# The tail of the first product in a spiking MLP: last tiles chunk by chunk, early statistics, unit loads between stores

## The diff under test

The last three tiles instead of the last two end together. Their chunks 0 to 3 run tile by tile, their chunks 4 to 11 in turn over the three tiles. During tiles 9 to 11 the statistics of tiles 0 to 8 are aggregated for every chunk into one triplet (count, mean, count times variance) that takes the place of the last of these tiles' triplets; the final aggregation reads this one and those of tiles 9 to 15. The unit loads are issued at ten fixed places between the stores. The input spikes of tile 15 are made during the end jobs. Roots, affine settings, scaling and unit spikes have new places, counted from the last job of their pair of chunks (`FINAL`). Products of the parameters that don't depend on statistics are made once beforehand, and the rsqrt step has one operation fewer. Loads of residual 1 and unit 11 swap places.

```diff
@@ -29,7 +29,8 @@
 STAGES = 4
 UNITS = 6
 RESIDS = 3
-LAST = G - 2
+LAST = G - 3
+EARLY = LAST - 4
 
 
 def pair_of(s):
@@ -37,8 +38,16 @@
     return (s + G - XRING) % G
 
 
-JOBS = [(s, m) for s in range(LAST) for m in range(HC)] + [(s, m) for m in range(HC) for s in range(LAST, G)]
+ENDS = G - LAST
+JOBS = [(s, m) for s in range(LAST) for m in range(HC)]
+JOBS += [(s, m) for s in range(LAST, G) for m in range(4)]
+JOBS += [(s, m) for m in range(4, HC) for s in range(LAST, G)]
+END_JOBS = ENDS * HC
 JOB = {sm: j for j, sm in enumerate(JOBS)}
+
+FINAL = [max(i for i in range(END_JOBS) if JOBS[LAST * HC + i][1] // 2 == q) for q in range(HP)]
+
+UNIT_LOADS = {7: 0, 9: 1, 13: 2, 16: 3, 19: 4, 22: 5, 25: 6, 28: 7, 31: 8, 34: 9}
 
 
 def spiking_mlp(nc, x, fc1_w, fc1_b, fc1_gamma, fc1_beta, fc2_w, fc2_b, fc2_gamma, fc2_beta, out):
@@ -58,7 +67,8 @@
         affine1 = sb("affine1", [P, G, 2 * T * KC], F32)
         par1 = sb("par1", [P, 3, HC], F32)
         par2 = sb("par2", [P, 3, KC], F32)
-        scale1 = sb("scale1", [P, 3, HC], F32)
+        scale1 = sb("scale1", [P, 2, HC], F32)
+        fixed = sb("fixed", [P, 4, HC], F32)
         scale2 = sb("scale2", [P, 2, KC], F32)
         affine2 = sb("affine2", [P, 2, HC], F32)
         tiny = sb("tiny", [P, 12, HC], F32)
@@ -81,6 +91,7 @@
         o += KC * H // 2
         over_w1 = o
         h_stats = mem[:, o:o + HC * G * T * 6].rearrange("p (m s v) -> p m s v", m=HC, v=6)
+        h_triplets = h_stats.rearrange("p m s (e v) -> p m (s e) v", v=3)
         o += HC * G * T * 6
         spikes1 = mem[:, o:o + SPIKE_RING * SPIKES].bitcast(F8).rearrange("p (r k n) -> p r k n", r=SPIKE_RING, k=KC)
         o += SPIKE_RING * SPIKES
@@ -139,6 +150,7 @@
         g1_done = sem("g1_done")
         g1_read = sem("g1_read")
         h_counted = sem("h_counted")
+        early_part = sem("early_part")
         h_stored = [sem(f"h_stored{r}") for r in range(STAGES)]
         affine2_ready = sem("affine2_ready")
         h_loaded = [sem(f"h_loaded{r}") for r in range(UNITS)]
@@ -214,23 +226,18 @@
                     store_hidden(JOB[s, m])
                     if m == 8:
                         reload(s + 1 + XRING)
-            for q in range(HP):
-                for j in range(LAST * HC + 4 * q, LAST * HC + 4 * q + 4):
-                    store_hidden(j)
-                if q == 0:
-                    for u in range(UNITS):
-                        load_hidden(u)
-                if q >= 3:
-                    load_hidden(UNITS + q - 3)
-            load_hidden(UNITS + 3)
+            for i in range(END_JOBS):
+                store_hidden(LAST * HC + i)
+                if i in UNIT_LOADS:
+                    load_hidden(UNIT_LOADS[i])
 
             sp.wait_ge(affine2_ready, HP)
             for r in range(STAGES):
                 sp.wait_ge(h_stored[r], 16 * len(JOBS) // STAGES)
             load_resid(0)
             load_hidden(UNITS + 4)
+            load_resid(1)
             load_hidden(UNITS + 5)
-            load_resid(1)
             load_resid(2)
             for n in range(1, G):
                 load_hidden((n + 1) * HP)
@@ -322,18 +329,18 @@
             def affine2_root(q):
                 root(2 + q, tiny[:, 3, 2 * q:2 * q + 2], tiny[:, 2, 2 * q:2 * q + 2])
 
-            for q in range(HP):
-                j = LAST * HC + 4 * q
-                keep_hidden(j)
-                if q > 0:
-                    affine2_root(q - 1)
-                keep_hidden(j + 1)
-                keep_hidden(j + 2)
-                if q > 0:
-                    scale_hidden(q - 1, 0)
-                keep_hidden(j + 3)
-                if q > 0:
-                    scale_hidden(q - 1, 1)
+            for i in range(END_JOBS):
+                keep_hidden(LAST * HC + i)
+                if i < T * KC // 2:
+                    normalise(G - 1, 2 * i)
+                    normalise(G - 1, 2 * i + 1)
+                for q in range(HP):
+                    if i == FINAL[q] + 2:
+                        affine2_root(q)
+                    if i == FINAL[q] + 3:
+                        scale_hidden(q, 0)
+                    if i == FINAL[q] + 4:
+                        scale_hidden(q, 1)
             affine2_root(HP - 1)
             for i in range(2):
                 scale_hidden(HP - 1, i)
@@ -403,10 +410,9 @@
             def newton_rsqrt(dst, var, tmp, n):
                 dve.wait_ge(root_out, n)
                 link(dve.reciprocal(dst, dst))
-                link(dve.tensor_tensor(tmp, dst, dst, ALU.mult))
+                link(dve.scalar_tensor_tensor(out=tmp, in0=dst, scalar=-0.5, in1=dst, op0=ALU.mult, op1=ALU.mult))
                 link(dve.tensor_tensor(tmp, tmp, var, ALU.mult))
-                link(dve.tensor_scalar(tmp, tmp, -0.5, 1.5, ALU.mult, ALU.add))
-                link(dve.tensor_tensor(dst, dst, tmp, ALU.mult))
+                link(dve.scalar_tensor_tensor(out=dst, in0=tmp, scalar=1.5, in1=dst, op0=ALU.add, op1=ALU.mult))
 
             sums = psum[:, GN_BANK, 0:G * T]
             dve.wait_ge(gn_sums, 2)
@@ -454,7 +460,12 @@
             dve.sem_inc(affine1_ready, 1)
 
             inv = scale1[:, 1, :]
-            link(dve.tensor_tensor(scale1[:, 2, :], inv, inv, ALU.mult))
+            bias, gamma, beta = par1[:, 0, :], par1[:, 1, :], par1[:, 2, :]
+            inv_squared, gain, inv_gain, offset = (fixed[:, i, :] for i in range(4))
+            link(dve.tensor_tensor(inv_squared, inv, inv, ALU.mult))
+            link(dve.tensor_scalar(gain, gamma, 1.0 / TAU, None, ALU.mult))
+            link(dve.tensor_tensor(inv_gain, gain, inv, ALU.mult))
+            link(dve.tensor_scalar(offset, beta, 1.0 / TAU, None, ALU.mult))
 
             HALF = KC * N
             LIF1_OPS = 2 * PAIR * (T - 1)
@@ -498,9 +509,22 @@
             for i in range(LIF1_OPS):
                 lif1(0, i)
             fire1(0)
+            def gather_early(m):
+
+                late = h_triplets[:, m, 8 * EARLY - 1, :]
+                link(dve.bn_aggr(h_moments[:, m, :], h_triplets[:, m, 0:8 * EARLY, :].rearrange("p s v -> p (s v)")))
+                dve.memset(late[:, 0:1], float(EARLY * TN)).then_inc(early_part, 1)
+                dve.tensor_copy(late[:, 1:2], h_moments[:, m, 0:1]).then_inc(early_part, 1)
+                dve.tensor_scalar(late[:, 2:3], h_moments[:, m, 1:2], float(EARLY * TN), None, ALU.mult
+                                  ).then_inc(early_part, 1)
+
             for s in range(LAST - 1):
                 for m in range(HC):
                     count_hidden(JOB[s, m])
+                    if s >= EARLY and m % 3 == 2:
+                        if s == EARLY and m == 2:
+                            dve.wait_ge(h_counted, EARLY * HC)
+                        gather_early((s - EARLY) * 4 + m // 3)
                     if m < LIF1_OPS // 2:
                         lif1(s + 1, 2 * m)
                         lif1(s + 1, 2 * m + 1)
@@ -550,14 +574,13 @@
                 dve.tensor_scalar(spikes2[n % 2][:, 2 * q:2 * q + 2, :], hid[:, u % UNITS, :, :], 1.0, None, ALU.is_ge,
                                   saturate=False).then_inc(spikes2_ready, 1)
 
-            t2, t3, t4, t5 = (tiny[:, i, :] for i in (2, 3, 4, 5))
-            bias, gamma, beta = par1[:, 0, :], par1[:, 1, :], par1[:, 2, :]
+            t2, t3, t4, t5, t6 = (tiny[:, i, :] for i in (2, 3, 4, 5, 6))
 
             def moments(q):
                 at = slice(2 * q, 2 * q + 2)
                 for m in range(2 * q, 2 * q + 2):
-                    link(dve.bn_aggr(h_moments[:, m, :], h_stats[:, m, :, :].rearrange("p s v -> p (s v)")))
-                link(dve.tensor_tensor(t2[:, at], h_moments[:, at, 1], scale1[:, 2, at], ALU.mult))
+                    link(dve.bn_aggr(h_moments[:, m, :], h_triplets[:, m, 8 * EARLY - 1:, :].rearrange("p s v -> p (s v)")))
+                link(dve.tensor_tensor(t2[:, at], h_moments[:, at, 1], inv_squared[:, at], ALU.mult))
                 link(dve.tensor_scalar(t2[:, at], t2[:, at], EPS, None, ALU.add))
                 dve.sem_inc(root_in, 1)
                 link(dve.tensor_tensor(t5[:, at], h_moments[:, at, 0], inv[:, at], ALU.mult))
@@ -567,36 +590,33 @@
             def set_affine2(q):
                 at = slice(2 * q, 2 * q + 2)
                 newton_rsqrt(t3[:, at], t2[:, at], t4[:, at], 3 + q)
-                link(dve.tensor_tensor(t3[:, at], t3[:, at], gamma[:, at], ALU.mult))
-                link(dve.scalar_tensor_tensor(out=affine2[:, 0, at], in0=inv[:, at], scalar=1.0 / TAU, in1=t3[:, at],
-                                              op0=ALU.mult, op1=ALU.mult))
-                link(dve.tensor_tensor(t5[:, at], t5[:, at], t3[:, at], ALU.mult))
-                link(dve.tensor_tensor(t5[:, at], t5[:, at], beta[:, at], ALU.add))
-                link(dve.tensor_scalar(affine2[:, 1, at], t5[:, at], 1.0 / TAU, None, ALU.mult))
+                link(dve.tensor_tensor(affine2[:, 0, at], t3[:, at], inv_gain[:, at], ALU.mult))
```

(44 more changed lines are left out.)

## The program it belongs to

```python
def lif(x_seq):                    # over T, state v from 0
    v = v + (x - v) / 1.5
    s = (v >= 1); v = v * (1 - s)
def batchnorm(x, gamma, beta):     # mean and variance over T, B, N, per channel
    return gamma * (x - mean) * rsqrt(var + 1e-5) + beta

y = group_norm(x, 16)
h = lif(batchnorm(y, fc2_gamma, fc2_beta))
h = einsum('tbcn,hc->tbhn', h, fc1_w) + fc1_b          # H = 1536
h = lif(batchnorm(h, fc1_gamma, fc1_beta))
out = x + einsum('tbhn,ch->tbcn', h, fc2_w) + fc2_b
```

## Where the time went without the edit

| what | value |
| --- | --- |
| median of 3 runs | 1769.72 us (1769.47 to 1770.41) |
| the profiled execution | 1769.78 us, its span 1768.0 us |
| TensorE busy (matmul) | 1571.1 us, 89% |
| VectorE busy | 1469.4 us, 83% |
| ScalarE busy | 817.3 us, 46% |
| mean granted TensorE clock | 0.962 of full |
| HBM traffic | 259 GB/s over the span |

### Profiler output for the unedited kernel

The page is one execution under the profiler, slowest core; times in us unless marked ns, Lnnn a source line. Parts: engine busy times, 40 slices in busy tenths (PEclk is TensorE's granted clock), DMA queues, the critical chain, the costliest instruction groups (busy, mean ns, idle before and its releaser), DMA issues.

```text
span 1768.0 us, 22831 instructions
## 1 busy us (share of the span) xinstructions
PE 1571.1 (89%) x9300; PEld 908.1 (51%) x9300; DVE 1469.4 (83%) x2051; ACT 817.3 (46%) x691; POOL 21.4 (1%) x28
## 2 busy tenths in 40 slices
PE   0304999999999999999789799999999999999998
PEld 0202555555555555555445455555555555555555
DVE  5996777777776777779599999999999999999994
ACT  1504555555555555554343645444455445444440
POOL 0400000000000000000000000000000000000000
PEclk9656999999999999999998899999999999999999
DMA  9972666666666666445856877777877877777841
GB/s 325 367 287 107 256 257 250 236 240 241 255 255 255 255 255 255 201 203 203 350 210 237 310 296 286 285 278 293 308 279 283 314 292 291 284 275 297 302 154 55
DMA packets 125929, 459.02 MB, mean 260 GB/s; under 512 B 13568, under 2 KB 15104, under 8 KB 125696
## 3 DMA queue, kind: packets, MB, share of 16 engines
q1 hardware_dynamic: 119040, 452.82, 66.8%
q10 hardware_dynamic: 6784, 4.74, 0.8%
HBM read 264.85 MB, written 192.68 MB: 259 GB/s over the span
## 4 chain that ended last, share of the span: by engine, by line
PE 64%; DVE 30%; issue 3%; DMA 2%; ACT 1%; DVEq 0%; ACTq 0%
PE psum L692 39%; PE psum L709 24%; DVE x_mem L538 7%; DVE lif_state L535 7%; DVE spikes_mem L380 5%; DVE spikes_mem L550 2%; DVE mem L494 2%; DVE mem L550 2%; DVE mem L608 2%; DMA h_spill<-mem 1%; DMA mem<-in_L_conv_fc_w 1%; DVE h_moments L559 1%; DVE tiny L365 1%; DVE tiny L364 1%; ACT x_mem L290 0%
## 5 line engine op out<-in xcount | busy, mean ns | idle before, releaser
L692 PE MATMUL psum<-mem 128*128 128x392 fp8e4 x4608 | 777.2, 330 | 43.1 <-DVE mem L486 22.7
L692 PEld LDWEIGHTS psum<-mem 128*128 128x128 f16 x4608 | 448.2, 97 | 371.8 <-issue 53.6
L494 DVE BATCH_NORM_STATS2 mem<-mem 128x6 f32<-128x392 f32 x768 | 378.3, 555 | 208.8 <-ACT mem L299 208.5
L306 ACT ACTIVATE x_mem<-x_mem,affine 128x1568 f32<-128x1568 f32 x192 | 314.8, 1686 | 371.0 <-DMA x_mem<-h_spill 361.8
L299 ACT ACTIVATE mem<-psum 128x1568 f32<-128x1568 f32 x192 | 283.2, 1476 | 367.5 <-PE psum L692 353.5
L535 DVE SCALAR_TENSOR_TENSOR lif_state<-x_mem 128x784 f32<-128x784 f32 x288 | 267.4, 966 | 1.1 <-DVE affine L575 0.7
L538 DVE SCALAR_TENSOR_TENSOR x_mem<-lif_state,x_mem 128x784 f32<-128x784 f32 x288 | 267.5, 967 | 0.6
L709 PE MATMUL psum<-spikes_mem,w_hi 128*128 128x392 fp8e4 x1152 | 239.6, 330 | 22.4 <-DVE spikes_mem L550 22.4
L709 PE MATMUL psum<-mem,w_hi 128*128 128x392 fp8e4 x1152 | 244.4, 328 | 12.6 <-DVE mem L550 12.6
L709 PE MATMUL psum<-mem,w_lo 128*128 128x392 fp8e4 x1152 | 244.2, 328 | 0.0
L709 PE MATMUL psum<-spikes_mem,w_lo 128*128 128x392 fp8e4 x1152 | 239.1, 329 | 0.0
(11 more groups left out here) (83 smaller groups left out, 280.1 us busy)
## 6 DMA issues: line engine op xcount, KB each, us to landing
h_spill<-mem SPq DMA_DIRECT2D x192, 784.0 KB, 3.4
x_mem<-h_spill SPq DMA_DIRECT2D x96, 1568.0 KB, 8.4
x_mem<-in_x SPq DMA_DIRECT2D x112, 588.0 KB, 8.2
mem<-in_x SPq DMA_DIRECT2D x64, 588.0 KB, 11.3
out<-mem SPq DMA_DIRECT2D x64, 588.0 KB, 5.2
mem<-in_L_conv_fc_w ACTq DMA_DIRECT2D x2, 2304.0 KB, 19.9
par<-in_L_conv_fc_b ACTq DMA_DIRECT2D x1, 1.5 KB, 20.4
par<-in_L_conv_fc_gamma ACTq DMA_DIRECT2D x1, 1.5 KB, 20.3
```

The lines of the kernel that those rows point to most:

```text
L306: act.activation(hid[:, u % UNITS, i, :], hid[:, u % UNITS, i, :], ACT.Identity, scale=affine2[:, 0, m:m + 1], bias=affine2[:, 1, m:m + 1] ...
L494: ins = dve.bn_stats(h_stats[:, m, s * T + t, :], stage[:, j % STAGES, t * PN:(t + 1) * PN])
L692: ins = pe.matmul(halves[:, j % 2, t, :], w[:, k, m * P:(m + 1) * P], spikes1[:, s % SPIKE_RING, k, t * PN:(t + 1) * PN], start=(n == 0), ...
```

## Timing with the edit

Run time went down by 1.6%.

The kernel after takes 1741.24 us (median, 1740.42 to 1741.97) against 1769.6 us: a ratio of 0.984, 95% interval 0.9824 to 0.9855. That is 28.4 us less. Further executions of the kernel before, taken beside the experiments on two chips, have medians of 1770.76 and 1770.26 us, so a comparison of an experiment with the 1741.24 us of the kernel after is uncertain by about 1 us. Where the traces allow it, the moment at which the second product takes over (the handover) is compared as well.

The account below looks back on a forecast made before the run. TensorE bounds the early tiles, VectorE the stretch after a late store. Tile 13 from 787 us, its thirteenth job near 840 plus 4, then 118 us of VectorE to 963: fixed rhythm 26 us earlier, 1744 us, within 1735 to 1756.

Parts of the forecast that it names:

- a fixed rhythm: Second product, after 988.94 us: untouched by the change, so the gain is how much earlier that point comes, 26 us.
- TensorE's loss: From about 856 us TensorE is not fully busy: late store of 25.49 us, then VectorE the limit, then 11.4 us waiting.
- the earlier start: Start of the end group: the delayed store is that of the 17th job, so tile 13 starts near 787 us.
- The estimate for 171 values: End aggregations on VectorE: twelve of 1.88 us fall to 0.85 us each, 12 us off the limiting engine.
- The work moved to tiles 9 to 11: Tiles 9 to 11: the other part of the aggregations goes where VectorE has slack; no size given.
- The thirteenth job of the last three tiles: Counted from tile 13's start: reaches VectorE near 840 us, plus 4 us added.
- 118 us of VectorE's work and waits: From the thirteenth job to 963 us: VectorE's statistics, units, aggregations, affine settings and waits take 118 us.
- the 4 us added for the late spikes of tile 15: Before the thirteenth job: tile 15's membrane updates wait for normalisations placed a job later, 4 us.
- 7 us of waits: VectorE's stretch to 963 us: waits for roots, scaling and copies, about 7 us.
- The statistics and the six units: VectorE's stretch to 963 us: 24 counts of about 1.88 (45 us) and six units of about 7.4 us (44).
- five affine settings: VectorE's stretch to 963 us: the prediction counted six affine settings, 11 us.
- The feared counter-effect: End jobs: about 330 GB/s asked, stores late, in-order waits stall every job by a microsecond, 1775 us; slower 0.05.

## Review

### Why the prediction was right

28.4 us were gained where 26 were forecast (1741.24 against 1744 us), and for the reason given: the second product has a fixed rhythm, and only the moment at which it can begin moved, from 988.94 to 960.65 us in the chains of waits.

- **The main cause.** Before the change a stall, made by six loads of spilled hidden values (units) in one burst, held up the last 16 jobs of the first product, and from there VectorE was the limit (93.90 of 100 us busy, TensorE 78.58). Three parts of the change shorten that stretch and nearly add up. Alone in the kernel before, the spread loads gave 10.2 us, the early aggregation 8.4, the third end tile with the new places and formulas 11.5. Each taken back alone from the kernel after, they cost 8.7, 10.9 and 8.0 us by the median times, and 9.3, 10.9 and 7.0 us by the moment at which the second product takes over. None of them is the whole matter, and none is hidden. TensorE's clock is no rival cause: between 900 and 1000 us the granted clock was 0.90 of full before and 0.98 after, but before the change the chain of waits runs through VectorE from 883.46 to 988.94 us, where a slower TensorE only waits less. From the handover to the end both kernels take 779 us.
- **The burst.** A store issued behind six loads of 1568 KB took 25.49 us to land, where the median store takes 3.4. The fourth copy after it needs the same stage buffer, so ScalarE stood still for 13.7 us, and TensorE and VectorE behind it for 10.4 and 9.9. The prediction dated TensorE's loss from about 856 us, where the late store was issued; TensorE ran on until 873 us. It gave the stall no price of its own; the stall sits in the sum as the earlier start. With the loads alone spread in the kernel before, and with the burst alone put back into the kernel after, everything behind it shifts as a whole, by 9.4 and 9.3 us. The Trainium skill (DMA: Bandwidth & Descriptors, section Queues, rings and completion order) says that each DMA engine consumes the descriptors of a ring in order. The traces agree: with all six loads ahead of it in one queue the store took 25.49 us (24.67 in the kernel after with the burst put back), and the median store 3.4 to 3.7 us over the whole kernels.
- **The aggregations.** The estimate for 171 values was 0.85 us; measured 0.924, where 384 values take 1.884. Twelve of them save 11.5 us, and with the full aggregations put back alone the handover came 10.9 us later. In the kernel before, the shorter aggregations alone gave only 8.4 us, because the first two pairs' share fell into the wait for the late store. The work moved to tiles 9 to 11 was free, as forecast: 4.8 us more of VectorE in 52 us, with TensorE busy for all 52.
- **The terms of the sum.** The thirteenth job of the last three tiles was forecast at VectorE at 844 us; its statistics begin at 843.69, in this row of the chain (with those of the next job):

```profile
843.69 3.84 DVE mem L505 x8
```

- From there 118 us of VectorE's work and waits were forecast; 117.0 passed to the handover at 960.65. That both fit within 1 us is in part luck, since errors cancel. Of the 4 us added for the late spikes of tile 15, 2.6 were TensorE's waiting (row below: start, us, engine, and in brackets the idle time before it). ScalarE had that job's result ready at 841.03, and VectorE came to it 2.7 us later because it was behind with the first two pairs' affine and variance. In the 117.0 us VectorE is busy 106.4 and idle 10.5, where 7 us of waits were forecast. The statistics and the six units took 47.1 and 46.5 us instead of 45 and 44. Against that only five affine settings were left, of about 1.45 us each, 7 us instead of 11.

```profile
819.32 2.84 PE L712 MATMUL psum<-mem 128*128 128x392 fp8e4 x16 [2.58 <-DVE mem L497]
```

- **The feared counter-effect did not come.** The prediction's way to a slower kernel was that stores land late again and that in-order waits stall every job. All transfers together moved 308 GB/s from 900 to 960 us, near the 330 estimated. Stores landed more slowly there, in 6.0 us in the median (3.7 over the kernel, 11.3 at most), but no copy waited for one. The in-order waits between ScalarE and VectorE exist. They cost VectorE at most about 1.9 us for each pair (22.57 of 24.48 us busy), and TensorE one stall: ScalarE idles 6.14 us for the affine of the third pair, its next copy is late, and TensorE waits 3.42 us:

```profile
879.75 1.69 ACT L313 ACTIVATE x_mem<-x_mem,affine 128x1568 f32<-128x1568 f32 x1 [6.14 <-DVEq L597]
...
881.36 1.46 ACT L306 ACTIVATE mem<-psum 128x1568 f32<-128x1568 f32 x1
...
882.96 17.30 PE L712 MATMUL psum<-mem 128*128 128x392 fp8e4 x93 [3.42 <-ACT mem L306]
```

- **What is open.** The 7 to 8 us that remain with the loads spread and the aggregation early belong to the third tile together with the new places and the shorter formulas; these were not taken apart. An affine setting takes 1.45 us instead of 1.86, so the formulas are worth at most 2.5 us for six of them, by estimate. What speaks for the tile is the ratio of the two engines. With two tiles a pair of chunks gives VectorE 15.9 us of TensorE's time to hide 18.9 us of work, and the pairs follow each other every 19.8 us. With three it gives 23.8 us for 22.6 us of work, and they follow every 24.5. The two engines are then nearly level, and little more than the waits between them is left to gain here.

### What to carry to other kernels

Where a fixed rhythm follows a transition, find the one moment at which the rhythm can start and count the limiting engine's work up to it. What lies on the path to that moment moves the end nearly one for one: here a stall of VectorE of 9.9 us, 100 us earlier, cost 9.4 us at the end. Don't issue a burst of loads that nobody needs at once ahead of a store whose buffer somebody needs soon. And when the overlapped work for each step exceeds what the step hides, widen the step (three tiles, not two) and move statistics that are already complete to a stage where their engine has slack. An expectation for one fix among several must ask which of its savings fall into a wait that another cause keeps.

### What the runs showed of the hardware

The aggregation of batch statistics has a cost that grows with the number of values: 816 ns for 147, 924 for 171, 1111 for 216 and 1884 for 384 for each partition, that is about 4.5 ns for each value ((1884 - 816) / 237) and some 0.15 us fixed. Reading all tiles' statistics at the end is thus dear, though each partition reads only 384 numbers: taking the statistics of 392 fresh values took 554 ns.

During the burst, from 855 to 882 us of the kernel before, the core's DMA engines moved 419 GB/s; the mean over its span is 260.

```profile
DMA packets 1930, 11.32 MB, mean 419 GB/s; under 512 B 127, under 2 KB 127, under 8 KB 1929
```
